# Post-norm transformer layer on 8 cores: Wt loads queued before the second normalization pass, and bf16 statistics written directly

## What was changed

Three things. The ScalarE ops of the first layer norm write the mean and the reciprocal deviation directly as bf16, into `nmb` and `rstdb`, which get a place of their own (`OFF_HBOX`); the two VectorE copies are gone. The definition of `emit_wt_load` moves up. The calls `emit_wt_load(0)` and `emit_wt_load(1)` stand before `emit_ln1_apply(1)` instead of after it; their gate `t_p4done` is still the end of `emit_ht(0)` on TensorE.

```diff
--- before.py
+++ after.py
@@ -171,8 +171,8 @@
     rstd = sb("rstd", OFF_STATS + 6144, (128, TH), F32)
     nm2 = sb("nm2", OFF_LINV + 8192, (128, TH), F32)
     rstd2 = sb("rstd2", OFF_LINV + 10240, (128, TH), F32)
-    nmb = sb("nmb", OFF_STATS + 2048, (128, TH), BF16)
-    rstdb = sb("rstdb", OFF_STATS + 4096, (128, TH), BF16)
+    nmb = sb("nmb", OFF_HBOX, (128, TH), BF16)
+    rstdb = sb("rstdb", OFF_HBOX + 1024, (128, TH), BF16)
     idb = sb("idb", OFF_BVF, (128, 128), BF16)
     hb = sb("hb", OFF_SPARE, (128, 2048), BF16)
     linv0 = sb("linv0", OFF_LINV, (128, 2048), F32)
@@ -872,8 +872,10 @@
         cw_ = [("tC", t_stats)]
         if "extra_chain_wait" in st:
             cw_.append(st["extra_chain_wait"])
-        S.op("scalar", lambda e: e.activation(
-            nm_t[:, :], pbank(b1), AF.Copy, bias=0.0, scale=-1.0 / D),
+        nm_out = nmb if make_bf else nm_t
+        rs_out = rstdb if make_bf else rstd_t
+        S.op("scalar", lambda e, nm_out=nm_out: e.activation(
+            nm_out[:, :], pbank(b1), AF.Copy, bias=0.0, scale=-1.0 / D),
             wait=cw_)
         S.op("scalar", lambda e: e.activation(
             tmp1[:, :], pbank(b1), AF.Square, bias=0.0, scale=1.0 / D))
@@ -888,16 +890,9 @@
         v_r = S.n("vC")
         S.op("scalar", lambda e: e.activation(
             tmp1[:, :], tmp2[:, :], AF.Ln), wait=[("vC", v_r)])
-        S.op("scalar", lambda e, rstd_t=rstd_t: e.activation(
-            rstd_t[:, :], tmp1[:, :], AF.Exp, bias=0.0, scale=-0.5))
-        c_rstd = S.n("cC")
-        if make_bf:
-            S.op("vector", lambda e, nm_t=nm_t: e.tensor_copy(
-                nmb[:, :], nm_t[:, :]), wait=[("cC", c_rstd)])
-            S.op("vector", lambda e, rstd_t=rstd_t: e.tensor_copy(
-                rstdb[:, :], rstd_t[:, :]))
-            return ("vC", S.n("vC"))
-        return ("cC", c_rstd)
+        S.op("scalar", lambda e, rs_out=rs_out: e.activation(
+            rs_out[:, :], tmp1[:, :], AF.Exp, bias=0.0, scale=-0.5))
+        return ("cC", S.n("cC"))
 
     def p45_bank(i):
         return i % 4
@@ -949,22 +944,6 @@
             bank_free[bank] = ("vC", S.n("vC"))
             tile_i += 1
 
-    emit_p4(0, slots=attn_rest)
-    p3_done = [("cC", S.n("cC")), ("vC", S.n("vC")), ("gC", S.n("gC")),
-               ("tC", S.n("tC"))]
-    emit_ln1_apply(0)
-    emit_p4(1)
-    p4_t_end = ("tC", S.n("tC"))
-    def atdma(e):
-        src = At[:, :].rearrange("(c p) f -> p c f", p=128)
-        dst = atb[:, :].rearrange("p (c f) -> p c f", c=32)
-        return e.dma_start(out=dst, in_=src)
-    S.op("gpsimd", atdma, wait=list(p3_done) + [g_wv], inc="w2", k=16)
-    g_at = ("w2", S.n("w2"))
-    emit_ht(0)
-    hb_done_h0 = ("vC", S.n("vC"))
-    emit_ln1_apply(1)
-
     wt_ld = {}
     def emit_wt_load(pg):
         par = pg % 2
@@ -981,10 +960,27 @@
         S.op("gpsimd", wtdma, wait=waits, inc=sem, k=16)
         wt_ld[pg] = (sem, S.n(sem))
 
+    emit_p4(0, slots=attn_rest)
+    p3_done = [("cC", S.n("cC")), ("vC", S.n("vC")), ("gC", S.n("gC")),
+               ("tC", S.n("tC"))]
+    emit_ln1_apply(0)
+    emit_p4(1)
+    p4_t_end = ("tC", S.n("tC"))
+    def atdma(e):
+        src = At[:, :].rearrange("(c p) f -> p c f", p=128)
+        dst = atb[:, :].rearrange("p (c f) -> p c f", c=32)
+        return e.dma_start(out=dst, in_=src)
+    S.op("gpsimd", atdma, wait=list(p3_done) + [g_wv], inc="w2", k=16)
+    g_at = ("w2", S.n("w2"))
+    emit_ht(0)
+    hb_done_h0 = ("vC", S.n("vC"))
     t_p4done = ("tC", S.n("tC"))
     wt_first_gate = [t_p4done]
     emit_wt_load(0)
     emit_wt_load(1)
+    emit_ln1_apply(1)
+
+
     emit_ht(1)
     t_ht_end = ("tC", S.n("tC"))
     hb_done = ("vC", S.n("vC"))
```

## The computation

```python
def _L0_ffn_ref(x, W, b, A, B, probs):
    out = jnp.einsum('bsd,od->bso', x, W) + b
    h = jnp.einsum('bsd,erd->bser', x, A)
    contrib = jnp.einsum('bser,e,eor->bso', h, probs, B)
    return out + contrib
...
x = L0_attn_inputs                     # (4, 2048, 4096) f32
x = _layernorm(x + _L0_attn_ref(x, ...), axis=-1)
x = _layernorm(x + _L0_ffn_ref(x, ...), axis=-1)
```

## The kernel as it stood

| what | value |
|---|---|
| time, median of 3 runs | 2493.98 us (2493.37 to 2716.39) |
| time of the profiled execution | 2492.66 us |
| its span, slowest core (0) | 2490.9 us |
| spans of the 8 cores | 2474.6 to 2490.9 us |
| busy PE / PEld / DVE / ACT / POOL | 76 / 34 / 9 / 12 / 16 % of the span |
| mean granted TensorE clock, core 0 | 0.923 |
| chain that ended last | PE 69%; DMA 10%; POOL 6%; ACT 6%; issue 6%; DVE 2% |

### Profiler output for the unedited kernel

How to read it: one execution, slowest core, us unless ns; L and a number is a source line. 1 busy time by engine, 2 the same in 40 slices (tenths; PEclk the granted TensorE clock), 3 DMA queues, 4 the chain that set the end, 5 groups by cost and what they waited for, 6 DMA issues and landing times.

```text
span 2490.9 us, 20038 instructions; the slowest of 8 cores (2474.6 to 2490.9 us)
## 1 busy us (share of the span) xinstructions
PE 1902.3 (76%) x8591; PEld 835.4 (34%) x8762; DVE 229.0 (9%) x162; ACT 301.9 (12%) x413; POOL 392.3 (16%) x344
## 2 busy tenths in 40 slices
PE   0499999999999999999446676652688888888810
PEld 0144444444444444444222222211333333333300
DVE  0000000000000000001421030024000000000068
ACT  0000000000000000012254152220011111111110
POOL 1112121212121212100001101125000000000068
PEclk9999999999999999999668898886899999999955
DMA  9969888888889888820225555535335345253134
GB/s 143 97 62 86 79 79 86 79 86 79 86 79 87 74 79 75 78 34 1 34 39 78 83 78 79 76 43 65 60 44 68 41 61 68 35 68 50 18 108 162
DMA packets 415819, 176.11 MB, mean 71 GB/s; under 512 B 301555, under 2 KB 399987, under 8 KB 415476
## 3 DMA queue, kind: packets, MB, share of 16 engines
q0 software_dynamic: 404928, 157.32, 57.4%
q1 hardware_dynamic: 10804, 17.50, 2.0%
HBM read 315.32 MB, written 16.78 MB: 133 GB/s over the span
## 4 chain that ended last, share of the span: by engine, by line
PE 69%; DMA 10%; POOL 6%; ACT 6%; issue 6%; DVE 2%; another core or an unknown queue 1%; ACTq 0%; POOLq 0%; DVEq 0%
PE psA L335 20%; PE psB L335 18%; PE psA L1051 17%; DMA xjb<-xT 5%; PE psA L794 3%; DMA cwb<-cw 2%; POOL ob L1116 2%; POOL ob L1112 2%; ACT sqtmp L1009 2%; DMA Bmb<-Bm 1%; PE psA L392 1%; PE psB L392 1%; PE psA L685 1%; PE psA L1061 1%
## 5 line engine op out<-in xcount | busy, mean ns | idle before, releaser
L335 PE MATMUL psA<-xb,cwb 128*128 128x512 bf16 x2258 | 498.7, 379 | 101.4 <-DMA cwb<-cw 98.9
L335 PE MATMUL psB<-xb,cwb 128*128 128x512 bf16 x2258 | 498.4, 379 | 5.5 <-DMA cwb<-cw 3.0
L335 PEld LDWEIGHTS psA<-xb,cwb 128*128 128x128 bf16 x2304 | 223.6, 97 | 375.2 <-issue 101.8
L335 PEld LDWEIGHTS psB<-xb,cwb 128*128 128x128 bf16 x2304 | 223.5, 97 | 279.4 <-issue 5.7
L298 POOL DMA_DIRECT2D cwb<-cw x144 | 164.8, 1174 | 848.0 <-PE psA L335 415.5
L1051 PE MATMUL psA<-x1bA,wsF 128*128 128x512 bf16 x999 | 226.8, 381 | 38.3 <-DMA Bmb<-Bm 35.2
L1051 PEld LDWEIGHTS psA<-x1bA,wsF 128*128 128x128 bf16 x1024 | 100.3, 98 | 153.9 <-issue 38.5
L1051 PE MATMUL psA<-x1bB_lo,wsF 128*128 128x512 bf16 x504 | 114.9, 379 | 2.1 <-ACT sqtmp L1009 1.7
L1051 PE MATMUL psA<-x1bB_hi,wsF 128*128 128x512 bf16 x505 | 115.2, 379 | 0.4
L980 POOL DMA_DIRECT2D wsF<-Wt x16 | 26.9, 1682 | 546.9 <-PE psB L1027 442.1
L1027 PE MATMUL psB<-sqtmp,ones_s 128*128 128x512 bf16 x62 | 23.3, 376 | 88.9 <-ACT sqtmp L1009 88.6
(11 more groups left out here) (161 smaller groups left out, 1171.7 us busy)
## 6 DMA issues: line engine op xcount, KB each, us to landing
cwb<-cw POOLq DMA_DIRECT2D x144, 512.0 KB, 20.9
wsF<-Wt POOLq DMA_DIRECT2D x16, 2048.0 KB, 16.4
outT<-ob SPq DMA_DIRECT2D x64, 256.0 KB, 2.6
xb<-xT POOLq DMA_DIRECT2D x4, 2052.0 KB, 44.7
wsA<-projw POOLq DMA_DIRECT2D x8, 1024.0 KB, 8.9
wsB<-projw POOLq DMA_DIRECT2D x8, 1024.0 KB, 8.7
xjb<-xT POOLq DMA_DIRECT2D x64, 128.0 KB, 4.8
wqpre<-wq POOLq DMA_DIRECT2D x8, 256.0 KB, 31.5
```

What stands on the lines that cost most here:

```text
L335: return e.matmul(pbank(bank), buf[:, (w * 32 + dc) * 128:(w * 32 + dc + 1) * 128], xb[:, dc * (T + 2) + tokc * 512 + w: dc * (T + 2) + to ...
```

## Forecast, written ahead of the run

Half 1's normalization on VectorE and GpSimd, then Bmb's load (34.01 us), were taken to bound the kernel where the change acts. Gains 18 + 1.1 - 0.4 = 18.7 us, from 2494.0 to about 2475 us, range 2468 to 2482 us.

## Timing with the edit

New time over old: 0.9915, so faster.

The changed kernel took 2476.73 us (median of 10 runs, from 2467.7) against 2493.86 us before. The ratio is 0.9915 with a 95% interval of 0.9897 to 0.9933, so the gain is 17 to 26 us with 21 us as the middle (0.0085 x 2494). The two medians, 17.1 us apart, include executions of over 2700 us in which cores ran at a lower granted clock; the ratio leaves these out.

The account below looks back on a forecast made before the run.

Parts of the forecast that it names:

- The mechanism: Before the first W product: Wt loads issued early move under the normalization, so Bmb's load takes 16 instead of 34.0 us.
- the largest term of the sum: Bmb's load before the first W product: 16 instead of 34.0 us, a gain of 18 us, all on the chain.
- The cause: Before the first W product, Bmb's load takes 34.01 us because it queues behind two Wt loads issued 17 us before.
- How much was ahead: On the queue from 1712 us: first 4.19 MB (Wt) through at about 1746 us, then 2.1 MB (Bmb) in 14 us.
- The size: Bmb's load without Wt ahead: 14 us of its own plus about 2 us to start, a gain of 18 us.
- The two casts that fall away: Statistics casts before the normalization of half 1: 0.44 us each, about 1.1 us with their gaps, saved.
- The cost of issuing first: Before half 1's normalization, GpSimd issues from 1665.4 to 1668.9 us, but would be released at 1668.5 us: 0.4 us lost.
- The way to the other side: Half 1's normalization: GpSimd's eight ops and VectorE's slowed by half (20 us), ending near 2496 us; no separate chance given.

## Review

### Why the prediction was right

The prediction was 2475 us, a gain of 18.7 us; measured were 2476.7 us and, by the ratio, a gain of 21 us (17 to 26). The mechanism held. That the median came within 2 us of the forecast is partly luck: by the ratio the kernel takes about 2473 us, and the largest term of the sum was too small.

**The cause: Bmb's load waited behind the two Wt loads on the same queue. Right.** Before the change the two Wt loads were issued at 1710.24 us and Bmb, which TensorE needs for its first W product, at 1726.6 us; its second half landed 34.01 us after its issue. With the Wt loads issued right after half 0's last op on hb (the product with A, scaled, on VectorE) instead of 45 us behind it, and so moving under the normalization, it landed after 12.21 us. This is the main cause of the gain. With the loads moved alone, and the casts left in place, the kernel took 2472.55 us, ratio 0.9916 (0.9899 to 0.9932): that is the whole gain. With the kernel before and only the second Wt load put behind Bmb, Bmb landed after 16.49 us and the kernel took 2475.59 us (ratio 0.9926), though the same bytes crossed the queue in the same stretch. So it was above all the order on the queue, and not the amount of data in flight, that made the wait; the load behind still cost about 4 us against 12.21 us alone.

**How much was ahead.** The prediction read the first 4.19 MB of the queue's 6.29 MB as Wt, through at about 1746 us, and the last 2.1 MB as Bmb, in 14 us. By its slices that mark is at about 1744.5 us, and the bytes were not so divided. Wt moves in pieces of 512 B and Bmb in pieces of 8 KB. The DMA view of the kernel before, from 1700 us to Bmb's issue at 1726.61 us, then from there to 1737 us, then to 1751.1 us:

```profile
DMA packets 3451, 1.77 MB, mean 66 GB/s; under 512 B 1, under 2 KB 3451, under 8 KB 3451
```

```profile
DMA packets 2811, 1.43 MB, mean 138 GB/s; under 512 B 15, under 2 KB 2811, under 8 KB 2811
```

```profile
DMA packets 2121, 2.19 MB, mean 155 GB/s; under 512 B 29, under 2 KB 1975, under 8 KB 1975
```

When Bmb was issued, 2.4 MB of Wt were still ahead of it. No piece of Bmb moved in the next 10 us, and then the two moved side by side, Wt until 1751 us.

**The size: 18 us for this term. Right in kind, about 4 us short.** The prediction priced Bmb without Wt ahead at 2 us of start and 14 us of transfer, 16 us in all, from the last 2.1 MB of a queue that had been running for 33 us. Those slices run at 208 down to 16 GB/s, and part of what they moved was Wt. Alone, Bmb ran at up to 218 GB/s and took 12.2 us: 21.8 us gained on the slowest core instead of 18. Averaged over the cores, the stage from the last hb of half 0 to the first W product shrank by 19.5 us (93.8 to 74.3 us). Before the change the cores differed there by 6.5 us (90.7 to 97.2 us), and the slowest core, at 95.9 us, had more to gain than the mean; after it they differ by 0.8 us.

**The two casts that fall away: 1.1 us. Right.** With the statistics in bf16 alone, the way from that op to the normalization went from 4.28 to 3.22 us, and the kernel took 2493.31 us, ratio 0.9993 (0.9979 to 1.0006): too little to be told from nothing.

**The cost of issuing first: 0.4 us, because GpSimd would still be issuing the Wt loads when the statistics are ready. Right, in size and way.** In the changed kernel VectorE starts on time, GpSimd is through with issuing 0.55 us later, and the normalization takes 40.6 us from VectorE's start instead of 40.0 us. With the loads moved alone, GpSimd is through with issuing before the statistics are ready, and the cost shows elsewhere, in the first cast (0.81 us instead of 0.44). Either way about 0.4 to 0.6 us.

**The way to the other side: GpSimd and VectorE slowed by the Wt transfers under them, 2496 us. It did not come.** From the second op of each engine on, the ops of the normalization take 4.84 us on GpSimd (4.85 once) and 4.88 us on VectorE, before and after, though 120 GB/s run under them between 1665 and 1700 us in the changed kernel, where there was no DMA traffic before. The two stretches, first before (core 0), then after (core 4): start and end us, length, busy us of each engine, granted clock, DMA share, GB/s.

```profile
1670.00:1705.00 35.00, 0.00 (x0) 0.00 (x0) 34.27 (x8) 0.00 (x0) 34.00 (x8) 0.50 0.00 0
```

```profile
1665.00:1700.00 35.00, 0.00 (x0) 0.00 (x0) 34.37 (x7) 0.00 (x0) 33.99 (x9) 0.52 0.97 120
```

The sum on the slowest cores, from the last hb of half 0 to the first W product: -21.8 (Bmb), -1.1 (casts), +0.6 (issue), +0.35 from the end of the normalization to the end of the A product (16.4 to 16.7 us) and +0.14 from there to Bmb's second issue make -21.8, and 95.9 - 74.1 = 21.8 us was measured. Little is given back later: from the first W product to the end it is 729.7 us before and 730.8 us after, on average over the cores; what makes this 1.1 us was not traced.

### What to carry to other kernels

When the chain shows a long wait for a small load, look at what was issued on the same queue shortly before it. If that is data needed no earlier, issue it sooner under work that leaves the queue idle, or put it behind the small load: here the first way was worth 21 us and the second, with one moved call, 18 us. Do not count the load that goes behind as free: it cost the small one about 4 us. Price a load by an execution where it runs alone and not by its share of a busy queue, and expect the next load to become the gate: with Bmb in bytes of its own and loaded early, the first Wt load ended the wait on six of eight cores, and the kernel took 2472.21 us where 2459 to 2462 us had been expected. Of two runs with such a load early, one with both Wt loads together and one with the second held back until the A product had ended (2467.12 us), the times do not say which is faster.

### What the runs showed of the hardware that I had not expected

Two loads of 2 MB issued 1.7 us apart do not land as one after the other. Over all kernels and cores the first took 15.4 to 29.3 us with the second right behind it, and 15.5 to 20.4 us in the two runs where the second was issued at least 16 us later. In the kernel before, cores 0 and 1 show a pattern: core 1 issued at 1700.1 us and its first Wt load landed after 15.4 us; core 0 issued at 1710.2 us and waited 24.2 us. Cores 3, 5 and 6 issued later in their spans than 2, 4 and 7 and waited 22.9, 21.4 and 26.5 against 15.8, 15.7 and 17.8 us. Each core's times count from its own start, and no trace shows that two cores start together, so that a neighbour's loads were then under way is a guess. In the kernel with Bmb loaded early, besides, core 2 issued at 1697.2 and core 3 at 1703.8 us, and core 2 still waited 25.9 us. The Trainium skill, page "HBM Reference", section "Specifications (TRN2)", says that the two cores of a domain share its bandwidth, about 358 GB/s for each. The profile counts the bytes of these loads where they land, as bf16, while HBM is read as f32. On the page of the kernel after (packets and MB of the software queue, then HBM):

```profile
q0 software_dynamic: 404928, 157.32, 58.3%
...
HBM read 315.32 MB, written 16.78 MB: 135 GB/s over the span
```

So a Wt load that moves 150 GB/s reads about 300 GB/s, an estimate from these two lines and the slices above. That is close to the share but not over it. By the same doubling Bmb's best slice, 218 GB/s, would be 436 GB/s read, so there the core was not held to that share; what its neighbour did then is not known. No run measured a core with its neighbour at rest, so how much of the wait is the neighbour's and how much comes from the core's own second load stays open.

VectorE's first add of the normalization took 1.23 us before. In the changed kernel it took 5.71 us, and 5.10 us with the kernel before and only the bf16 statistics. These are the first two ops on VectorE after the change (timeline, start us, us):

```profile
1664.69 5.71 DVE L914 TENSOR_TENSOR res1lo<-res1lo,nmb 128x2048 bf16<-128x2048 bf16 x1 [1.67 <-ACT rstdb L893]
1670.50 4.88 DVE L916 TENSOR_TENSOR x1bB_lo<-res1lo,rstdb 128x2048 bf16<-128x2048 bf16 x1
```

Before, VectorE began 0.04 us ahead of GpSimd and was through in 1.23 us, while GpSimd's first op took 5.08 us. With the statistics alone GpSimd began 0.03 us ahead (1671.45 against 1671.48 us); its op took 4.04 us and VectorE's 5.10 us. Two engines started together thus work in turn, and each op of 1.23 us on VectorE costs 4.88 us beside GpSimd. The Trainium skill, page "SBUF — State Buffer", section "SBUF: two separate sides", says that the two share a pair of ports as an exclusive lock for a whole instruction, held by whichever starts first. The two orders of start agree with it. The changed kernel adds a case that this alone does not settle: VectorE starts 0.55 us ahead of GpSimd's op, while GpSimd is still issuing the Wt loads, and yet takes 5.71 us. Its end, 1670.40 us, lies 1.10 us behind that of GpSimd's first op (1665.24 + 4.06 = 1669.30 us), as if issuing had held VectorE up too; no run tested it. Half 0, which is on VectorE alone, is through in 21.2 us (1467.3 to 1488.5 us in the kernel before), where half 1, shared by both engines, takes 40.0 us; half 1 on VectorE alone was not tried.
